# Inverted residual: the depthwise taps of the second 128 channels in every second block on VectorE and ScalarE

**Profile.** How to read it: one execution, slowest core, us unless ns; L and a number is a source line. 1 busy time by engine, 2 the same in 40 slices (tenths; PEclk the granted TensorE clock), 3 DMA queues, 4 the chain that set the end, 5 groups by cost and what they waited for, 6 DMA issues and landing times. The chain is left out here.

```text
span 2046.5 us, 45706 instructions
## 1 busy us (share of the span) xinstructions
PE 1660.6 (81%) x15282; PEld 984.2 (48%) x15282; DVE 1374.5 (67%) x2690; ACT 1121.2 (55%) x2209; POOL 636.4 (31%) x577
## 2 busy tenths in 40 slices
PE   6979238888888888507888888888817999999998
PEld 5545125555555555105555555555303455555555
DVE  5538958888888888466888888888654333333424
ACT  1115218888888887345888888888652222222220
POOL 2010025555555554214555555555100000000000
PEclk9999769999999999858999999999857999999999
DMA  1759357666666664756666666666481010110100
GB/s 63 250 202 216 99 130 108 106 107 108 107 106 107 107 106 71 141 162 109 106 108 107 106 107 108 107 106 107 79 186 40 18 34 18 33 34 18 34 19 26
DMA packets 132285, 199.71 MB, mean 98 GB/s; under 512 B 28528, under 2 KB 47824, under 8 KB 131920
## 3 DMA queue, kind: packets, MB, share of 16 engines
q1 hardware_dynamic: 132176, 198.08, 51.5%
HBM read 73.72 MB, written 37.75 MB: 54 GB/s over the span
## 5 line engine op out<-in xcount | busy, mean ns | idle before, releaser
L719 PE MATMUL gates_l<-xh_l,w_l 128*112 128x512 f32 x3072 | 800.1, 409 | 124.4 <-ACT xh_l L756 124.1
L719 PEld LDWEIGHTS gates_l<-xh_l,w_l 128*112 128x112 f32 x3072 | 502.3, 176 | 422.0 <-issue 286.8
L683 POOL TENSOR_TENSOR xh_l<-hs,xh_l 48x512 fp32r<-48x512 f32 x252 | 299.7, 1189 | 444.3 <-ACT xh_l L756 444.3
L692 POOL TENSOR_TENSOR xh_l<-xf_l,xs_l 48x512 fp32r<-48x512 f32 x256 | 306.4, 1197 | 46.9 <-DVE xs_l L825 46.5
L1270 PE MATMUL b_dw<-b_hid,b_diag 32*32 32x512 f32 x9120 | 316.1, 603 | 0.0
L719 PE MATMUL gates_l<-xc_l,w_l 128*112 128x512 f32 x512 | 165.0, 404 | 137.7 <-DMA xc_l<-xs_l 131.6
L1270 PEld LDWEIGHTS b_dw<-b_hid,b_diag 32*32 32x32 f32 x9120 | 188.3, 103 | 117.2 <-issue 50.3
L849 DVE TENSOR_TENSOR hs<-gate_o_l,tanh_c_l 48x256 f32 (+1 forms) x512 | 193.3, 416 | 73.9 <-ACT tanh_c_l L785 70.1
L785 ACT ACTIVATE tanh_c_l<-cell_l 48x256 f32<-48x256 f32 x512 | 158.1, 343 | 98.3 <-DVE cell_l L840 98.3
L775 ACT ACTIVATE gate_if_l<-gates_l 112x512 f32<-112x512 f32 x256 | 151.1, 590 | 104.0 <-PE gates_l L719 100.9
L1338 ACT ACTIVATE b_h<-b_dw,b_bias_r 128x512 f32<-128x512 f32 x64 | 40.5, 683 | 287.2 <-PE b_dw L1270 287.2
(11 more groups left out here) (148 smaller groups left out, 1411.0 us busy)
## 6 DMA issues: line engine op xcount, KB each, us to landing
xc_l<-xs_l SPq DMA_DIRECT2D x512, 99.0 KB, 3.0
xh_l<-xs_l SPq DMA_DIRECT2D x512, 66.0 KB, 2.4
xf_l<-rows SPq DMA_DIRECT2D x256, 96.0 KB, 2.2
hs<-rows SPq DMA_DIRECT2D x32, 384.0 KB, 8.7
rows<-hs SPq DMA_DIRECT2D x32, 384.0 KB, 4.9
xr<-in_x_rows SPq DMA_DIRECT2D x24, 256.0 KB, 2.7
xc<-in_x_cols SPq DMA_DIRECT2D x24, 256.0 KB, 3.0
mixed<-stage SPq DMA_DIRECT2D x24, 256.0 KB, 2.9
```

The source lines that it names most:

```text
L683: pool.tensor_tensor(inner(xh[n:n + C, d, 1 - s, LO, :]), whole, inner(xh[n:n + C, d, 1 - s, HI, :]).bitcast(F32), ALU.subtract).then_inc( ...
L692: pool.tensor_tensor(inner(xh[f:f + C, d, s, HI, :]), wide(xf[f:f + C, s, :]), inner(x_rows(s, slice(f, f + C))).bitcast(F32), ALU.subtrac ...
L719: return nc.tensor.matmul(ps[d][m][0:K, :], w[:, d, q, m, :], padded(tile)[:, :, lo:lo + W], start=first, stop=last)
```

**Timings so far.**

| | before |
|---|---|
| median of 3 runs | 2055.23 us |
| profiled execution, its own time | 2048.24 us |
| its span | 2046.5 us |
| mean granted clock of TensorE | 0.936 |
| PE busy | 1660.6 us (81%) |
| DVE busy | 1374.5 us (67%) |
| ACT busy | 1121.2 us (55%) |

**Task.**

```python
h = jnp.einsum('oc,bchw->bohw', w1, x)               # 48 -> 288 channels
h = jax.nn.relu(_bn(h, g1, b1, m1, v1))
h = jax.lax.conv_general_dilated(h, wd, window_strides=(1, 1), padding=((1, 1), (1, 1)),
                                 feature_group_count=HID, ...)   # depthwise 3x3
h = jax.nn.relu(_bn(h, gd, bd, md, vd))
h = jnp.einsum('oc,bchw->bohw', w2, h)               # 288 -> 48 channels
h = _bn(h, g2, b2, m2, v2)
return x + h
```

**Modification.** In every even block (`k % 2 == 0`) TensorE leaves out the depthwise piece of set 1. In its place ScalarE writes the centre tap (Copy with a scale) of 128x2048 into a new buffer `acc_v`, VectorE adds the eight other taps onto it in three portions (3, 2 and 3 taps) between its other work, each with a wait for the one before, and ScalarE squashes the sum in one instruction of 128x2048 at the start of the next block. As the channels keep their order there, the reduction takes the weights of `r = 0` for all four rows. The `dw` banks of all other sets are squashed by ScalarE alone, four instructions of 128x512 where it had two; VectorE's squash is gone.

```diff
--- before.py
+++ after.py
@@ -1131,6 +1131,7 @@
     EPB = 5
     PRO = 2 * EPB
     ORDER = [(dy, dx) for dy in (0, -1, 1) for dx in range(3)]
+    INNER = [tap for tap in ORDER if tap != (0, 1)]
     with ctx:
         sems = []
         ctx.callback(release, nc, sems)
@@ -1148,6 +1149,7 @@
         xs = sb("b_xs", [P, XRING, 2, BW])
         hid = [sb(f"b_hid{g}", [P, RING, B, WP]) for g in range(SETS)]
         hid_r = sb("b_hid_r", [P, H + 2, QB, WP])
+        acc_v = sb("b_acc_v", [P, BLK * B, W])
         acc_r = sb("b_acc_r", [P, BLK * QB, W])
         h2 = sb("b_h2", [P, 2, SETS, BLK, BW])
         h2_r = sb("b_h2_r", [P, 2, BLK, QB * W])
@@ -1164,12 +1166,30 @@
         kept_d = sem("b_kept_dve")
         depth = sem("b_depth")
         squashed_a = sem("b_squashed_act")
-        squashed_d = sem("b_squashed_dve")
+        begun_v = sem("b_begun_v")
+        taps_v = sem("b_taps_v")
+        squashed_v = sem("b_squashed_v")
         taps_r = sem("b_taps_r")
         squashed_r = sem("b_squashed_r")
         reduced = sem("b_reduced")
         final = sem("b_final")
         stored = [sem(f"b_stored{s}") for s in range(2)]
+
+        def on_dve(k, g):
+
+            return g == 1 and k % 2 == 0
+
+        def sets_before(k, g):
+
+            return sum(not on_dve(a, b) for a in range(k + 1) for b in range(SETS) if (a, b) < (k, g))
+
+        def pieces(k, dy):
+
+            first, end = max(BLK * k + dy, 0), BLK * k + dy + BLK
+            cut = min(end, first - first % RING + RING)
+            for a, b in ((first, cut), (cut, end)):
+                if a < b:
+                    yield a - BLK * k - dy, a % RING, b - a
 
         def by_act(e):
 
@@ -1256,9 +1276,8 @@
                     pe.wait_ge(kept_a, by_act(ahead))
                     pe.wait_ge(kept_d, by_dve(ahead))
 
-                    if 2 * k + g:
-                        pe.wait_ge(squashed_a, 2 * (2 * k + g))
-                        pe.wait_ge(squashed_d, 2 * (2 * k + g))
+                    if sets_before(k, g):
+                        pe.wait_ge(squashed_a, BLK * sets_before(k, g))
                     for n, (dy, dx) in enumerate(ORDER):
                         for i in range(BLK):
                             for j in range(BLK):
@@ -1273,8 +1292,9 @@
                     mm.then_inc(depth, 1)
 
                 def reduce_main(k, p):
-                    pe.wait_ge(squashed_a, 4 * k + 4)
-                    pe.wait_ge(squashed_d, 4 * k + 4)
+                    pe.wait_ge(squashed_a, BLK * sets_before(k, SETS))
+                    if on_dve(k, 1):
+                        pe.wait_ge(squashed_v, k // 2 + 1)
                     pe.wait_ge(squashed_r, k + 1)
 
                     if k:
@@ -1282,7 +1302,7 @@
                     for g in range(SETS):
                         for h in range(2):
                             r = 2 * p + h
-                            nc.tensor.matmul(ys[p][h * HALF:(h + 1) * HALF, :], w2s[:, r * SETS + g, :], h2[:, k % 2, g, r, :],
+                            nc.tensor.matmul(ys[p][h * HALF:(h + 1) * HALF, :], w2s[:, (0 if on_dve(k, g) else r) * SETS + g, :], h2[:, k % 2, g, r, :],
                                              start=(g == 0), stop=False, skip_group_check=True)
 
                 def reduce_rest(k, p):
@@ -1306,7 +1326,8 @@
                         reduce_rest(k - 1, 0)
                     if more:
                         expand(k + 2, 1)
-                    depthwise(k, 1)
+                    if not on_dve(k, 1):
+                        depthwise(k, 1)
                     if more:
                         expand(k + 2, 2)
                     if k:
@@ -1332,21 +1353,38 @@
                         nc.scalar.activation(dst, view(banks(e)[h], n), ACT.Relu, bias=bias_h[:, g:g + 1]).then_inc(kept_a, 1)
 
                 def squash(k, g):
-                    act.wait_ge(depth, 2 * k + g + 1)
-                    for r in range(2):
+                    act.wait_ge(depth, sets_before(k, g) + 1)
+                    for r in range(BLK):
                         at = r * SETS + g
                         nc.scalar.activation(h2[:, k % 2, g, r, :], dw[r][:, :], ACT.Relu, bias=bias_r[:, at:at + 1]
                                              ).then_inc(squashed_a, 1)
+
+                def begin_v(k):
+                    ahead = EPB * (k + 1) + 3
+                    act.wait_ge(kept_a, by_act(ahead))
+                    act.wait_ge(kept_d, by_dve(ahead))
+                    src = hid[1][:, BLK * k % RING:BLK * k % RING + BLK, :, 1:1 + W].rearrange("p r b w -> p (r b) w")
+                    nc.scalar.activation(acc_v[:, :, :], src, ACT.Copy, scale=wds[:, 1, 4:5]).then_inc(begun_v, 1)
+
+                def squash_v(k):
+                    act.wait_ge(taps_v, 8 * (k // 2) + 8)
+                    nc.scalar.activation(h2[:, k % 2, 1, :, :].rearrange("p r n -> p (r n)"), acc_v[:, :, :].rearrange("p r w -> p (r w)"),
+                                         ACT.Relu, bias=bias_r[:, 1:2]).then_inc(squashed_v, 1)
                 for k in range(2):
                     for n in range(EPB):
                         keep(k, n, (0,))
                 for k in range(NBLK):
                     more = k + 2 < NBLK
+                    if on_dve(k, 1):
+                        begin_v(k)
+                    elif k:
+                        squash_v(k - 1)
                     squash(k, 0)
                     if more:
                         keep(k + 2, 0, (0, 1))
                         keep(k + 2, 1, (0, 1))
-                    squash(k, 1)
+                    if not on_dve(k, 1):
+                        squash(k, 1)
                     if more:
                         keep(k + 2, 2, (0, 1))
                         keep(k + 2, 3, (0, 1))
@@ -1375,12 +1413,22 @@
                     keep(n // EPB, n % EPB)
                 dve.wait_ge(pads, 8)
 
-                def squash(k, g):
-                    dve.wait_ge(depth, 2 * k + g + 1)
-                    for r in range(2, BLK):
-                        at = r * SETS + g
-                        nc.vector.tensor_scalar(h2[:, k % 2, g, r, :], dw[r][:, :], bias_r[:, at:at + 1], 0.0, ALU.add, ALU.max
-                                                ).then_inc(squashed_d, 1)
+                def taps_set(k, some):
+
+                    for n in some:
+                        dy, dx = INNER[n]
+                        if n == 0:
+                            ahead = EPB * (k + 1) + 3
+                            dve.wait_ge(kept_a, by_act(ahead))
+                            dve.wait_ge(kept_d, by_dve(ahead))
+                            dve.wait_ge(begun_v, k // 2 + 1)
+                        else:
+                            dve.wait_ge(taps_v, 8 * (k // 2) + n)
+                        for at, slot, rows in pieces(k, dy):
+                            src = hid[1][:, slot:slot + rows, :, dx:dx + W].rearrange("p r b w -> p (r b) w")
+                            part = acc_v[:, at * B:(at + rows) * B, :]
+                            nxt = nc.vector.scalar_tensor_tensor(part, src, wds[:, 1, 3 * dy + 3 + dx:3 * dy + 4 + dx], part, ALU.mult, ALU.add)
+                        nxt.then_inc(taps_v, 1)
 
                 def taps(k, some):
                     for n in some:
@@ -1416,15 +1464,18 @@
                     nc.vector.scalar_tensor_tensor(o[:, k % 2, p, :], ys[p][:, :], bias_o[:, 0:1], xs[:, k % XRING, p, :],
                                                    ALU.add, ALU.add).then_inc(final, 1)
                 for k in range(NBLK):
-                    taps(k, range(0, 3))
-                    squash(k, 0)
-                    taps(k, range(3, 9))
+                    taps(k, range(9))
                     squash_rest(k)
+                    if on_dve(k, 1):
+                        taps_set(k, range(0, 3))
                     if k:
                         finish(k - 1, 0)
-                    squash(k, 1)
+                    if on_dve(k, 1):
+                        taps_set(k, range(3, 5))
                     if k:
                         finish(k - 1, 1)
+                    if on_dve(k, 1):
+                        taps_set(k, range(5, 8))
                 for p in range(2):
                     finish(NBLK - 1, p)
```

**Predicted.** The prediction took TensorE to bound the last stage; 7 x 7.4 us plus 2 us in the last pair sum to 54 us, so 2001 us. It predicted 2003 us, range 1988 to 2027 us.

**Effect.** Run time went down by 2.3%.

The kernel became faster: the median is 2007.01 us (2002.95 to 2013.56, 4 runs) against 2054.37 us before, a ratio of 0.9773 with a 95% interval of 0.9748 to 0.9797. The profiled execution took 2013.56 us (span 2011.8 us), the slowest of the four. Its inverted residual starts late (first depthwise matmul at 1570.16 us, before at 1558.67 us) after code that the change doesn't touch; so what follows compares the stage alone, the inverted residual from that matmul to the end of VectorE's last finish. It took 482.97 us before (1558.67 to 2041.64) and 437.45 us after (1570.16 to 2007.61): 45.5 us less.

A forecast was written before the change was run, and what follows sets the result against it.

The forecast's parts named there:

- The pair without a disturbance: An even and an odd block in the last stage: about 53 us instead of 60.46, 7.4 us less.
- The taps: VectorE's eight new operations of 128x2048 per even block, estimated at 2.44 us each, stay hidden behind TensorE without slack.
- taps of 3.0 us: Upper bound for VectorE's new operation: a pair would gain only about 3 us, the time be near 2030 us.
- The last pair: Final two blocks, without expansions: TensorE waits some 6.6 us for VectorE's taps and gains about 2 us.
- The step that failed: Each of seven pairs of blocks before the final one gains 7.4 us, 7 x 7.4 in the sum.
- The forecast way to a slower kernel: VectorE's taps over 3.5 us each make it the bound, over 61 us a pair: about 2062 us; slower had chance 0.06.

**Why the prediction was right, and where it missed.**

The prediction was 2003 us with a range of 1988 to 2027 us, and faster with a chance of 0.91; the kernel took 2007.01 us.

**The main cause.** TensorE's matmuls bound the stage (the inverted residual, from its first depthwise matmul on), and the change takes 8 of 32 depthwise pieces of up to 9.68 us, some 77 us, off TensorE. The stage became 45.5 us shorter, 482.97 to 437.45 us. The other half of the change, ScalarE squashing all PSUM banks, made the kernel slower when it was done alone: 2070.26 us against 2054.68, 13.5 us more in the stage. The other 32 us or so of the 77 did not come back: about 16 us (7 pairs of 2.26 us) because work of ScalarE is no longer hidden, 8 us by TensorE's clock and 7.6 us in the last pair, as told below.

**The pair without a disturbance**, an even block and the odd one behind it, was forecast at 53 us instead of 60.46, with an even block of 21.9 and an odd block of 31.1 us. The pair from 1627.70 to 1680.74 us has 21.99 and 31.05, together 53.04 us. That only 7.4 of the 9.68 us come back is ScalarE's doing: in the even block squashes and evictions are no longer hidden by a depthwise piece (+1.44 us), and in the odd block the expansion waits for four squashes instead of two (+0.82 us).

**The taps** were forecast to be hidden, with no slack: hidden they are, with little slack. The tap of 128x2048 was estimated at 2.44 us and took 2.35. With seven of the eight taps left out, pairs in the middle kept their 53.05 us (54.70 with a dip of the clock); with two more, 4.7 us of VectorE's time, TensorE waited 3.03 us for them and a pair grew by 4.75 us, the rest being clock. That kernel also shows what taps of 3.0 us would do, which the prediction had near 2030 us: its ten take as long as eight of 2.94 us, and it took 2038.24 us in one run. The estimate erred in the slope: from 512 to 2048 columns the tap grew by 1.04 ns per column (2349 - 751 ns over 1536), not the 1.10 ns taken from an operation between 256 and 512 columns. The Trainium skill, on the page "VectorE: DVE Perf Modes", in the section on the TRN2 errata, gives 691 and 2291 ns for an fp32 tensor_tensor at 512 and 2048 columns; adding that difference to the 751 ns gives an estimate of 2.35 us, and the trace agrees with 2349 ns.

**The last pair** was forecast to gain about 2 us, with a wait of some 6.6 us for the taps. It gained 2.1 us (54.98 to 52.86) with a wait of 6.24 us. The wait was right, the sum in part luck: a piece of 9.68 us less and a wait of 6.24 us more would be a gain of 3.4 us, and 1.46 us of that went to the reduction behind the wait, which ran at a granted clock of 0.57 and took 3.33 us instead of 1.87. With one tap instead of eight, wait and slow reduction were gone and that pair took 45.17 us.

**The step that failed** is that every pair but the last would gain 7.4 us, 7 x 7.4 in the sum. It took all matmuls of the even block at the full clock that they had before. In five of six even blocks in the middle of the profiled execution the reduction behind a 1.34 us wait for ScalarE ran at a granted clock of 0.53 to 0.54 and took 3.3 to 3.5 us instead of 1.87 (in one of the five the fall came earlier, and the reduction took 3.07 us at 0.61). Such a block lasts 23.64 us instead of 21.99, so the five cost 5 x 1.65 = 8.2 us, and 45.5 + 8.2 comes to 53.7, the forecast 54 us. That it fits so well is in part luck: the first pair gained 6.15 us and not 7.4, and some pairs before the change were 0.1 to 0.8 us longer than 60.46. With 1.1 us of matmuls whose results nobody reads put into the 1.34 us wait, the clock stayed at 1.00 in all six, and the stage was 53.1 us shorter than before. The Trainium skill, on the page "TensorE: Matmul & The Clock Gate", in the section "A second HAM failure mode: psum-queue depth-cycling", says of another kernel that small idles of TensorE between groups of matmuls, as PSUM banks are cycled through, make its clock swing between the two levels, and puts the loss between the bursts. The trace agrees on the swing, 1.00 in the 1.34 us idle and 0.53 in the reduction behind it; but here the loss lies in the burst itself, 3.37 us for a reduction of 1.87.

**The forecast way to a slower kernel**, taps of over 3.5 us from the padded source or shared memory, did not come: 2349 ns.

The number of dips differs from kernel to kernel: of the six even blocks in the middle five after the change, three with one tap, one with ten taps and none with the wait filled, in one execution each. After the change and with one tap, once the first block had a dip all later ones had it; what decides when the first comes stays open. So part of the spread of the changed kernel's runs, 2002.95 to 2013.56 us, may be theirs; the other runs have no trace, and this was not tested. Why the stage starts at 1568 to 1570 us in all traces with changed code and at 1558.67 us in the trace of before stays open too: 8.9 of the 11.5 us are there at VectorE's last step of the recurrent layers, which starts at 1453.9 us before and 1462.8 us after, and the profiled execution of before was itself 6 us below its median.

**What to carry to other kernels.**

When work is taken off the bounding engine, price what it was hiding: here a 9.68 us piece gave back 7.4 us, as evictions came out from under it. Then look at the gaps that are left on TensorE: a wait of 1.34 us can cost another 1.65 us by the clock, and even matmuls without a use, put into it, kept the clock up. An engine with idle time (VectorE was busy for 35.25 us of a pair of 54.96) has little room if the idle time lies on the wrong side of its deadline: two more taps, 4.7 us, made a pair 4.75 us longer.

**What was not expected of the hardware.**

TensorE's granted clock fell behind short waits in the middle of dense work: behind 1.34 us without a matmul in five of six even blocks (0.53 to 0.61 in the reduction behind), behind some 3.0 us in all six odd blocks of the kernel with ten taps (0.53 to 0.67), and with the 6.24 us wait of the last pair (0.57 behind it). In the kernel before, TensorE was at work for 1.00 us of the one such wait of a block, and the clock stayed at 1.00 (stretch and its length, busy PE, PEld, DVE, ACT and POOL, granted clock, DMA share, GB/s; PEld is TensorE's loading of weights):

```profile
1620.36:1621.70 1.34, 1.00 (x17) 0.76 (x17) 0.29 (x1) 1.26 (x2) 0.00 (x0) 1.00 0.00 0
```

Behind the 1.34 us waits the fall came not in the wait but after it: the expansion that follows (1.13 us) still ran at 1.00 in the pair that starts at 1735.43 us, and the reduction after it at 0.53. So the chain shows the loss as slow work of an innocent group. In the long wait of the last pair the clock fell while TensorE waited (0.68 over the 6.24 us).
